# The gated recurrence of an adaptive-norm mixture block: a step split into u and a carried part, with tanh and Silu only, and a residual sum on GpSimd

**Profile.** One profiled execution on the slowest core, in us unless ns is written; L12 is line 12 of the kernel. 1 busy time (PEld: TensorE's weight loads), 2 busy tenths in 40 slices (PEclk: granted clock), 3 DMA queues, 4 the chain that ended last, 5 costly groups with the idle time before them and its releaser, 6 DMA issues.

```text
span 736.4 us, 33392 instructions
## 1 busy us (share of the span) xinstructions
PE 705.5 (96%) x12892; PEld 532.1 (72%) x12892; DVE 443.7 (60%) x2715; ACT 422.3 (57%) x2689; POOL 128.4 (17%) x219
## 2 busy tenths in 40 slices
PE   8999999999999999999999999999999999999796
PEld 4677676667777777677777777777777777777685
DVE  6455555565665656666666666666666666667455
ACT  6655555556666555566666555666566656655332
POOL 2001111111110111111111111111111112222332
PEclk9999999999999999999999999999999999999999
DMA  8914000605422000063221001632210253322751
GB/s 309 349 65 177 6 6 7 234 6 182 153 90 84 14 13 14 13 218 134 92 89 57 20 14 34 244 116 77 86 54 17 89 200 99 100 96 95 285 166 51
DMA packets 45455, 76.55 MB, mean 104 GB/s; under 512 B 6284, under 2 KB 27090, under 8 KB 45170
## 3 DMA queue, kind: packets, MB, share of 16 engines
q1 hardware_dynamic: 41058, 68.40, 26.2%
q0 software_dynamic: 2368, 4.85, 2.3%
q10 hardware_dynamic: 1872, 1.18, 0.6%
HBM read 14.31 MB, written 21.04 MB: 48 GB/s over the span
## 4 chain that ended last, share of the span: by engine, by line
PE 81%; DVE 7%; ACT 4%; issue 3%; DMA 2%; SPq 0%; POOL 0%; DVEq 0%; POOLq 0%
PE nr_bank L1124 24%; PE s_bank L1124 24%; PE hid_bank_b L1124 9%; PE work L1124 7%; PE z_bank L1124 6%; PE y_bank L1124 6%; PE hid_bank_a L1124 5%; ACT r_fac L687 3%; DVE nr_bank L1017 3%; DMA xs_sb<-rows,x_index 2%; DVE s_ring L1021 1%; DVE fin_g L1101 1%; DVE hid_b L1083 1%; DVE o_sb L1105 1%; ACT h_ring L711 0%
## 5 line engine op out<-in xcount | busy, mean ns | idle before, releaser
L687 ACT ACTIVATE r_fac<-nr_bank 128x8 f32<-128x8 f32 x512 | 91.6, 179 | 248.4 <-PE nr_bank L1124 247.3
L1124 PE MATMUL s_bank<-s_ring,ws_sb 128*64 128x128 f32 x2048 | 221.2, 293 | 9.8 <-DVE s_ring L1021 2.4
L1124 PEld LDWEIGHTS nr_bank<-h_ring,w_sb 128*64 128x64 f32 x4096 | 167.4, 136 | 74.5 <-DVE h_ring L1025 71.7
L1124 PE MATMUL nr_bank<-h_ring,w_sb 128*64 128x16 f32 (+1 forms) x4096 | 213.5, 219 | 0.4 <-DVE h_ring L1025 0.2
L1017 DVE TENSOR_TENSOR_SCAN nr_bank<-r_fac,nr_bank 128x16 f32<-128x16 f32 x512 | 99.9, 195 | 157.3 <-ACT r_fac L687 152.9
L1124 PEld LDWEIGHTS s_bank<-s_ring,ws_sb 128*64 128x64 f32 x2048 | 106.9, 135 | 84.2 <-DVE s_ring L1021 53.9
L1025 DVE TENSOR_TENSOR_SCAN h_ring<-z_fac,h_ring 128x24 f32<-128x24 f32 x512 | 106.6, 208 | 97.0 <-ACT h_ring L711 96.0
L1124 PE MATMUL z_bank<-h_ring,w_sb 128*64 128x16 f32 x2048 | 142.5, 209 | 0.0
L1124 PEld LDWEIGHTS z_bank<-h_ring,w_sb 128*64 128x64 f32 x2048 | 106.2, 138 | 0.0
L711 ACT ACTIVATE h_ring<-nr_bank 128x16 f32<-128x16 f32 x512 | 95.5, 187 | 15.0 <-DVE nr_bank L1017 3.3
L709 ACT ACTIVATE z_fac<-z_bank 128x8 f32<-128x8 f32 x512 | 91.4, 179 | 1.0 <-PE z_bank L1124 0.5
(11 more groups left out here) (179 smaller groups left out, 958.2 us busy)
## 6 DMA issues: line engine op xcount, KB each, us to landing
wx<-w_all SPq DMA_DIRECT2D x66, 578.0 KB, 3.4
rows<-zeros SPq DMA_DIRECT2D x3, 4096.0 KB, 14.4
w_all<-in_w SPq DMA_DIRECT2D x2, 2048.0 KB, 15.7
xs_sb<-rows SPq DMA_DIRECT2D x54, 64.0 KB, 2.6
rows<-y_sb SPq DMA_DIRECT2D x54, 64.0 KB, 1.8
x_sb<-in_x SPq DMA_DIRECT2D x1, 1920.0 KB, 9.5
out<-o_sb SPq DMA_DIRECT2D x20, 64.0 KB
y_rows<-y_sb SPq DMA_DIRECT2D x12, 64.0 KB, 2.3
```

The source lines that it names most:

```text
L687: nc.scalar.activation(r_fac[:, t % 2, :, 1], r_cols(q, t), ACT.Sigmoid).then_inc(rn_ready, 1)
L1124: last = nc.tensor.matmul(out[c:c + COLS], weights[:, c:c + COLS], moving, start=start, stop=stop, skip_group_check=skip_group_check)
```

**Timings so far.**

| | before |
|---|---|
| time, median of 3 runs | 738.36 us (738.14 to 739.0) |
| the profiled execution's own time, its span | 738.57 us, 736.4 us |
| mean granted TensorE clock | 0.997 of full speed |
| PE (matmul), PEld (weight load) busy | 96%, 72% |
| DVE (VectorE), ACT (ScalarE) busy | 60%, 57% |
| POOL (GpSimd) busy | 17% |
| idle of ACT before the sigmoid of r | 248.4 us |
| idle of DVE before the n scan, before the h scan | 157.3 us, 97.0 us |
| weight loads for r in four steps in a row begin at | 400.33, 401.62, 402.88, 404.16 us |

**Reference program.**

```python
h = layernorm(x) * (1 + ca) + sa            # ca, sa, ga ... from silu(c) @ wmod
# in order over the 512 tokens, 8 sequences at once:
    h_ssm = silu(h_ssm @ A.T + bxt)                     # 64 wide
    y_ssm = h_ssm @ Cw.T + Cb + dxt
    r = sigmoid(i_r + h_r); z = sigmoid(i_z + h_z)      # i_ from the token, h_ = h_rnn @ W_hh.T + b_hh
    n = tanh(i_n + r * h_n)
    h_rnn = (1 - z) * n + z * h_rnn                     # 128 wide
    fused = gx[:, :1] * y_ssm + gx[:, 1:2] * (h_rnn @ proj_w.T + proj_b)   # gx = sigmoid(...)
x = x + ga * fused
h = layernorm(x) * (1 + cb) + sb
x = x + gb * p[top] * expert[top](h)                    # relu MLP 128 -> 512 -> 128, softmax router
```

**Change tried.** The state in h_ring is kept as 2h. With v = tanh(-z/2), u = (v + 1) n and mw = (v - 1) 2h(previous), the new state is u - mw / 2. The product for r is taken in two parts that add up in PSUM: that of mw (`carried`, issued at the end of the step before) and that of u; n and z use the whole state. Sigmoids become tanh, the state's sigmoid and product become one Silu on ScalarE, and the factors go into scaled copies of the weights (wg). h_ring is contiguous (8 columns a step), the state product has 64 weight columns in place of 128, the products of n and z have 16 and 8 columns in place of 32 and 16. i_n and i_z pass through the work bank and are copied by ScalarE with their bias. GpSimd makes ga * mix and its sum with x (`attend`). The softmax of the router is spread over steps 12 to 15, the layer norm of the next tiles and the final sums over other steps than before.

```diff
+            def attend(j):
+
+                xs = x_sb[:, j * P:(j + 1) * P]
+                ge(eng, mix_ready, j + 1)
+                nc.gpsimd.tensor_tensor(mixg[:, :], mix[:, :], mod_ga, ALU.mult).then_inc(mixg_done, 1)
+                ge(eng, mixg_done, j + 1)
+                nc.gpsimd.tensor_tensor(xs, mixg[:, :], xs, ALU.add).then_inc(x1_ready, 1)
...
+            for at, src, columns, by in ((WG_R, W_HH, 2 * P, 0.5), (WG_N, W_HH + 2 * P, P, 0.25), (WG_M, W_HH, P, -0.25)):
+                nc.gpsimd.tensor_scalar(wg[:, at:at + columns], w_sb[:, src:src + columns], by, None,
+                                        ALU.mult).then_inc(wg_scaled, 1)
+            nc.gpsimd.tensor_scalar(w_sb[:, W_PROJ:W_PROJ + P], w_sb[:, W_PROJ:W_PROJ + P], 0.5, None,
...
+                if t == 4 and exists(c - 1):
+                    attend(c - 1)
...
+            def seed_nh(q):
+                nc.scalar.copy(n_pairs(q, 0, P)[:, :, 0], n_seed[:, :]).then_inc(n_seeded, 1)
+
+            def copy_ni(j, q):
+                ge(eng, in_filled, j + 1)
+                nc.scalar.activation(n_pairs(q, 0, P)[:, :, 1], work[:, 0:P], ACT.Identity,
+                                     bias=n_bias[:, 0:1]).then_inc(n_seeded, 1)
+
+            def copy_z(j, q):
+                ge(eng, iz_filled, j + 1)
+                nc.scalar.activation(z_cols(q, 0, P), work[:, 0:P], ACT.Identity,
+                                     bias=gate_bias[:, 1:2]).then_inc(z_seeded, 1)
...
-                    nc.scalar.activation(r_fac[:, t % 2, :, 1], r_cols(q, t),
-                                         ACT.Sigmoid).then_inc(rn_ready, 1)
+                    nc.scalar.activation(r_fac[:, k, :, 1], r_cols(q, t), ACT.Tanh, scale=0.5).then_inc(rn_ready, 1)
                 if 0 < g <= NT * T:
                     ge(eng, s_ready, g)
-                    if t == 5 and exists(c + 1):
-                        seed_s(1 - q)
-                    nc.scalar.activation(s_fac[0:SSM, :], s_cols(g - 1, SSM), ACT.Sigmoid).then_inc(s_fac_ready, 1)
-                late = [(kind, n) for place, (kind, n, second) in enumerate(UNITS.get(g - 1, []))
-                        if place > 0 and not second and kind in "XAC"]
-                full = exists(c) and t in (2, 5, 12)
-                for kind, n in late:
-                    if kind == "C" or not full:
-                        leave_psum(kind, n)
+                    nc.scalar.activation(s_ring[0:SSM, pq, pt, 0:B], s_cols(g - 1), ACT.Silu).then_inc(hs_ready, 1)
+                if exists(c):
+                    ge(eng, z_ready, g + 1)
+                    nc.scalar.activation(v_fac[:, k, :], z_cols(q, t), ACT.Tanh, scale=-0.5).then_inc(sig_ready, 1)
+                    ge(eng, pre_n_ready, g + 1)
+                    nc.scalar.activation(n_fac[:, k, :], n_pairs(q, t)[:, :, 1], ACT.Tanh).then_inc(tanh_ready, 1)
...
-                        nc.scalar.activation(g_sb[:, :], work[:, Y_G:Y_G + 2], ACT.Sigmoid).then_inc(gates_ready, 1)
-                    if t == 12:
-                        exponentials(j)
-                if exists(c):
-                    ge(eng, z_ready, g + 1)
-                    nc.scalar.activation(z_fac[:, t % 2, :, 2], z_cols(g), ACT.Sigmoid).then_inc(sig_ready, 1)
-                    ge(eng, pre_n_ready, g + 1)
-                    nc.scalar.activation(scan_data(pq, pt).rearrange("p (b m) -> p b m", m=3)[:, :, 0:3:2],
-                                         n_pairs(q, t)[:, :, 1:2].to_broadcast([P, B, 2]),
-                                         ACT.Tanh).then_inc(tanh_ready, 1)
...
-                    pairs = nr_bank[q][:, 2 * t * B:2 * (t + 1) * B]
+                    pairs = nz_bank[q][:, 2 * t * B:2 * (t + 1) * B]
                     nc.vector.tensor_tensor_scan(pairs, r_fac[:, k, :, :].rearrange("p b k -> p (b k)"), pairs,
                                                  0.0, ALU.mult, ALU.add).then_inc(pre_n_ready, 1)
-                if 0 < g <= NT * T:
-                    ge(eng, s_fac_ready, g)
-                    nc.vector.tensor_tensor(s_ring[0:SSM, pq, pt, 0:B], s_cols(g - 1, SSM), s_fac[0:SSM, :],
-                                            ALU.mult).then_inc(hs_ready, 1)
                 if exists(c):
+                    ge(eng, sig_ready, g + 1)
+                    nc.vector.scalar_tensor_tensor(out=mw[:, k, :], in0=v_fac[:, k, :], scalar=1.0,
+                                                   in1=h_ring[:, pq, pt, :], op0=ALU.subtract,
+                                                   op1=ALU.mult).then_inc(uw_ready, 1)
                     ge(eng, tanh_ready, g + 1)
-                    nc.vector.tensor_tensor_scan(h_ring[:, q, t, 0:3 * B],
-                                                 z_fac[:, k, :, :].rearrange("p b m -> p (b m)"),
-                                                 scan_data(pq, pt), 0.0, ALU.mult, ALU.add).then_inc(h_ready, 1)
+                    nc.vector.scalar_tensor_tensor(out=u[:, k, :], in0=v_fac[:, k, :], scalar=1.0,
+                                                   in1=n_fac[:, k, :], op0=ALU.add, op1=ALU.mult).then_inc(uw_ready, 1)
+                    ge(eng, uw_ready, 2 * g + 2)
+                    nc.vector.scalar_tensor_tensor(out=h_ring[:, q, t, :], in0=mw[:, k, :], scalar=-0.5,
+                                                   in1=u[:, k, :], op0=ALU.mult, op1=ALU.add).then_inc(h_ready, 1)
                 j = c - 1
                 if exists(j):
-                    xs = x_sb[:, j * P:(j + 1) * P]
+                    if t == 2:
+                        ge(eng, gates_raw, j + 1)
+                        nc.vector.tensor_scalar(g_sb[:, :], g_raw[:, :], 0.5, 0.5, ALU.mult,
+                                                ALU.add).then_inc(gates_ready, 1)
                     if t == 3:
                         ge(eng, yr_ready, j + 1)
                         nc.vector.scalar_tensor_tensor(out=mix[:, :], in0=work[:, Y_S:Y_S + P],
                                                        scalar=g_sb[:, 0:1], in1=yr_sb[:, :],
                                                        op0=ALU.mult, op1=ALU.add).then_inc(mix_ready, 1)
-                    if t == 4:
-                        ge(eng, mix_ready, j + 1)
-                        nc.vector.tensor_tensor(mixg[:, :], mix[:, :], mod_ga, ALU.mult).then_inc(mixg_done, 1)
-                    if t == 5:
-                        ge(eng, mixg_done, j + 1)
-                        nc.vector.tensor_tensor(xs, mixg[:, :], xs, ALU.add).then_inc(x1_ready, 1)
+                    if t == 6:
                         ge(eng, x1_ready, j + 1)
                         post(j, 0)
-                    if t in (6, 7, 8):
+                        post(j, 1)
...
+                return mm(s_cols(g, S_WIDE), ws_sb[:, 0:SSM], s_ring[:, pq, pt, :],
                           start=False, stop=True, skip_group_check=True)
+
+            def carried(g):
+
+                q, t = g // T % 2, g % T
+                if g == 1:
+                    eng.wait_ge(wg_scaled, WG_PARTS)
+                ge(eng, uw_ready, 2 * g - 1)
+                mm(r_cols(q, t), wg[:, WG_M:WG_M + P], mw[:, (g - 1) % 2, :], start=False, stop=True, skip_group_check=True)
...
+                    k = (t - 1) % 2
+                    ge(eng, uw_ready, 2 * g)
+                    mm(r_cols(q, t), wg[:, WG_R:WG_R + P] if g else w_sb[:, W_HH:W_HH + P], u[:, k, :],
+                       start=False, stop=True, skip_group_check=True).then_inc(r_ready, 1)
                     ge(eng, h_ready, g)
-                    if t in (2, 3) and exists(c + 1):
-                        ge(eng, n_seeded, 2 * c + 1 + t)
-                    h = h_of(pq, pt, HW)
-                    mm(r_cols(q, t, R_WIDE), w_sb[:, W_HH:W_HH + P], h[:, 0:R_WIDE],
-                       start=False, stop=True, skip_group_check=True).then_inc(r_ready, 1)
-                    if t == 4 and exists(c + 1):
-                        ge(eng, r_seeded, c + 2)
-                    mm(n_pairs(q, t, N_WIDE)[:, :, 0], w_sb[:, W_HH + 2 * P:W_HH + 3 * P], h[:, 0:N_WIDE],
+                    if g == 0:
+                        ge(eng, n_seeded, 2)
+                    if t == 14 and exists(c + 1):
+                        ge(eng, z_seeded, c + 2)
+                    mm(n_pairs(q, t), wg[:, WG_N:WG_N + P] if g else w_sb[:, W_HH + 2 * P:W_HH + 3 * P],
+                       h_ring[:, pq, pt, :].unsqueeze(2).to_broadcast([P, B, 2]),
                        start=False, stop=True, skip_group_check=True).then_inc(rn_ready, 1)
-                    if t == 6 and exists(c + 1):
-                        ge(eng, z_seeded, c + 2)
-                    z = z_cols(g, Z_WIDE)
-                    mm(z, w_sb[:, W_HH + P:W_HH + 2 * P], h[:, 0:z.shape[1]],
+                    if g == 0:
+                        ge(eng, z_seeded, 1)
+                    if t == 2 and exists(c + 1):
+                        ge(eng, n_seeded, 2 * c + 3)
+                    if t == 9 and exists(c + 1):
```

(160 more changed lines are left out.)

127 lines of the change are left out of this document (57 added, 70 removed).

**Outcome.** Run time went down by 2.4%.

The changed kernel takes 720.43 us (719.23 to 721.04) against 738.25 us of the kernel before in the same measurement: a ratio of 0.9755, 95% interval 0.9738 to 0.9772, 17.8 us less.

The account below looks back on a forecast made before the run. The prediction took a 512-step recurrence, a ring of waits through TensorE, ScalarE and VectorE, as the bound: 36 us gained, 16 us given back, net about 20 us less, 718 us, 8 times in 10 between 698 and 742 us.

Parts of the forecast that it names:

- the ring of waits: In each of 512 steps, TensorE, ScalarE and VectorE wait on one another; 1.26 us, 1.19 without the h scan.
- the term: Per step, u's operation of 0.14 us replaces the h scan of 0.21, a gain of about 0.07 us.
- the ideal gain: Over the whole recurrence, 512 steps times 0.07 us, 36 us saved.
- The give-back: In steps that also evict 128 columns the n scan comes late, costing about 0.03 us a step on average, 16 us.
- a relief of VectorE in two steps of sixteen: The attention sum moves to GpSimd, which takes work off VectorE in two of sixteen steps; no size in us given.
- TensorE had room: Each step adds four narrow matmuls and narrows two state matmuls; TensorE can fit them, eight loads having taken 0.23 us.
- n barely off the ring: The product for n starts about 0.18 us after r and is there just ahead of the tanh of r.
- z as the danger: If z's load, 0.17 us later, closes the ring, a step takes about 1.30 us, the kernel 755 us; slower had 0.22.

**Why the prediction was right in time and partly wrong in its terms.**

**Main cause: the ring of waits of a step shrank from 1.27 to 1.21 us, because r starts from u and no longer from h.** The prediction said that the recurrence is bound by one ring through TensorE, ScalarE and VectorE, and that the change takes h out of it. That holds. With r made from the whole state again and all else of the change kept, the kernel took 809.8 us (1.096 of the kernel before), its steps 1.40 to 1.41 us: exactly the 0.20 from u to h on top of 1.21. So the split is worth 0.20 us a step, and the new operations, which make h in two steps of VectorE where one scan made it, take 0.14 of that back. In the changed kernel the ring is 0.22 us from u to the weight load, 0.34 to the tanh of r, 0.21 to the scan, 0.23 to the tanh of n, 0.21 to u. The recurrence became 19.6 us shorter and the kernel 17.8 us (738.25 to 720.43). The granted clock was 0.997 of full speed in both. What the narrower products, the Silu in place of two operations and the moved side work brought was not measured each by itself; together, without the split, they end at 809.8 us.

**The size of the term was wrong: 0.04 us a step from the shorter operation, not 0.07, and 0.06 in all.** The prediction replaced the 0.21 us of the h scan by 0.14 us for a VectorE operation of eight columns, taken from a tensor-tensor product. The scalar-tensor-tensor operations that make mw, u and h took 0.17, and the time from the last VectorE operation of the ring to the load of r fell from 0.26 to 0.22 us. The rest came from two terms that the prediction left as they were: about 0.01 us each between the load and the tanh of r, and between the tanh of n and the next step. From the median steps (1.267 and 1.208 us) the ideal gain is 30 us and not 36.

**The give-back was too large: some 10 us, not 16, and less than half of it is of the kind foretold.** The prediction expected VectorE, with four operations of the ring in place of three, to make the scan late in steps with wide evictions. Against the median step of each kernel, the steps lost 10.7 us over the run before and 21.2 after. Late scans are part of it, as foretold: behind a wide operation on VectorE they cost 4.7 us in 35 steps before and 9.1 in 86 steps after, and of these the relu of 128 columns that VectorE makes for an expert accounts for 1.1 us before and 3.9 after. That is 4.4 us more where 16 were expected; it is read from the traces, and no run moved these evictions. Not foretold: nine steps of 1.88 us, 6 us in all, in which TensorE waits for a relu that the change had moved behind the tanh of n on ScalarE. With this relu put ahead again they fell to 1.34 to 1.54 us, the recurrence from 638.5 to 633.6 us, and the kernel took 716.6 us (ratio 0.971 against 0.976, with intervals that just touch). About 2 us are 28 steps in which the h operation takes 0.31 us beside GpSimd's sum. Against these stands some 3 us less between the load and the tanh of r. The two errors, 6 us in the gain and 5 to 6 us in the give-back, cancelled: that the sum came out within 3 us of the measured time is in part luck.

**GpSimd's sum did not relieve anything.** The prediction counted it as a relief of VectorE in two steps of sixteen. Back on VectorE the kernel took 717.3 us (ratio 0.972, 0.969 to 0.975), no slower than the change (0.976, 0.974 to 0.977) and likely faster: VectorE has room there, and next to GpSimd's 0.47 us addition the h operation was held to 0.31 us. The longest h operation fell from 321 to 170 ns with the sum on VectorE. The Trainium skill, "SBUF — State Buffer", section "SBUF: two separate sides", says that a VectorE operation with two SBUF inputs and a GpSimd operation that reads SBUF exclude each other for an instruction. The trace agrees as far as it goes: the h operation, which has two such inputs, ended 0.02 us after GpSimd's addition.

**TensorE had room.** It looks like the bound after the change (weight loads busy 90%, the chain 87% on PE), and the prediction said that it is not. With the four matmuls of the carried product left out the weight loads stood idle for 84.5 us before those of r in place of 2.7, and the steps stayed at 1.20 to 1.21 us, the run at 716.3 us.

**n and z were nearer than foretold.** The prediction had n barely off the ring and z as the danger, at 1.30 us a step if it closed the ring. It had the load of n 0.18 us after that of r, where it is 0.20. In the trace the ways by r, n and z all come to 1.21 us: z is loaded 0.12 after n, its tanh starts 0.34 later, and the tanh of n follows in 0.12, just when the scan is through. With n and z made from an older state the step stayed at 1.20 to 1.21 us (717.9 us for the kernel), so r's way holds it alone; z did not make it longer. With r made from an older state it stayed too (721.7 us), but there r still queued behind the carried product, which waits for mw; so whether n's way would hold the step alone is not shown.

**What to carry to other kernels.**

In a recurrence, look for the ring of waits and add up start to start; an engine at 97% can still be off it, and the test is to take work from that engine and look at the undisturbed step. Splitting a linear product so that its late operand is the earliest thing computed takes a whole operation out of the ring even though it adds work. When an instruction stream is reordered around such a ring, look for the steps that got longest, not the mean: an eviction moved behind two small operations made nine steps half as long again (1.88 us in place of 1.21).

**What was not expected of the hardware.**

- A VectorE scalar-tensor-tensor operation of 128x8 in SBUF takes 167 ns (the median of mw, u and h). The tensor-tensor product of 128x8 that the prediction measured by takes 140 to 148 ns in the kernel before, and the same instruction 155 to 163 ns in the kernel after. An independent operation can start before the one ahead has ended (mw at 403.62, u at 403.74); h, which needs u, starts 0.20 us after it.
- ScalarE's operations of eight columns each take 0.16 to 0.18 us, yet start down to 0.07 us apart (r at 403.09, the state's Silu at 403.16).
- Tanh, Silu, Relu, Identity and Copy ran from one table load of 1.28 us at the start of the run; the kernel before had two, ahead of its first Copy and of its first sigmoid.
